# Routing positions and scattered stores moved to later steps of an attention and mixture-of-experts kernel

**Trace summary.** One profiled execution on the slowest core, in us unless ns is written; L12 is line 12 of the kernel. 1 busy time (PEld: TensorE's weight loads), 2 busy tenths in 40 slices (PEclk: granted clock), 3 DMA queues, 4 the chain that ended last, 5 costly groups with the idle time before them and its releaser, 6 DMA issues.

```text
span 828.4 us, 19775 instructions
## 1 busy us (share of the span) xinstructions
PE 752.9 (91%) x5787; PEld 434.2 (52%) x5788; DVE 477.3 (58%) x1466; ACT 466.0 (56%) x882; POOL 320.3 (39%) x445
## 2 busy tenths in 40 slices
PE   6889999999999999999998789999999999999930
PEld 3323333433333433333433225888999999999920
DVE  2566566787666687666787886356543333333334
ACT  2768667568567568658557574333343434344318
POOL 2132122042545042546042564234655443344435
PEclk9999999999999999999999999999999999999975
DMA  6003700010103010102010105487999888788757
GB/s 164 1 2 102 255 2 1 1 53 27 52 15 115 1 53 27 51 10 97 2 51 1 53 34 182 120 212 177 246 266 273 216 216 211 213 201 212 171 143 295
DMA packets 68109, 93.69 MB, mean 113 GB/s; under 512 B 9696, under 2 KB 45376, under 8 KB 67904
## 3 DMA queue, kind: packets, MB, share of 16 engines
q1 hardware_dynamic: 53344, 73.77, 27.9%
q0 software_dynamic: 13296, 17.83, 11.7%
q10 hardware_dynamic: 1392, 1.12, 0.5%
HBM read 65.30 MB, written 27.41 MB: 112 GB/s over the span
## 4 chain that ended last, share of the span: by engine, by line
PE 73%; DVE 9%; ACT 6%; issue 4%; DMA 3%; POOL 3%; SPq 1%; DVEq 0%; ACTq 0%; POOLq 0%
PE scores L699 16%; PE scores L784 14%; PE scores L795 14%; PE acc L719 12%; ACT p_sb L835 5%; PE scores L633 3%; PE misc L650 3%; DVE p_sb L1127 2%; PE misc L627 2%; PE scores L772 2%; PE misc L638 2%; DMA x_scratch<-x_in,dest 2%; PE misc L607 1%; DVE fst L1332 1%; POOL expert_in_scratch L1368 1%
## 5 line engine op out<-in xcount | busy, mean ns | idle before, releaser
L835 ACT ACTIVATE p_sb<-scores 128x1024 f32<-128x1024 f32 (+3 forms) x384 | 295.2, 815 | 145.2 <-PE scores L699 145.1
L1127 DVE TENSOR_SCALAR p_sb<-p_sb 128x1024 f32<-128x1024 f32 (+3 forms) x384 | 226.8, 603 | 110.3 <-ACT p_sb L835 106.6
L1349 POOL TENSOR_SCALAR_AFFINE_SELECT p_sb<-p_sb 128x256 f32<-128x256 f32 x256 | 111.7, 448 | 313.7 <-DVE p_sb L1127 313.7
L699 PE MATMUL scores<-heads 32*128 32x512 f32 (+3 forms) x1536 | 178.2, 532 | 22.3 <-ACT p_sb L835 19.4
L1401 POOL DMA_INDIRECT x_scratch<-x_in,dest x71 | 110.1, 1551 | 150.9 <-DMA x_scratch<-x_in,dest 71.4
L936 ACT ACTIVATE x_t<-scores,b_t 128x128 f32<-128x128 f32 x284 | 81.2, 368 | 148.4 <-PE scores L784 145.3
L719 PE MATMUL acc<-p_sb,v_aug 128*17 128x512 f32 (+3 forms) x1536 | 161.0, 491 | 0.0
L784 PE MATMUL scores<-x_t,w_sb 128*128 128x128 f32 x1136 | 139.6, 276 | 0.4 <-ACT x_t L927 0.4
L795 PE MATMUL scores<-w_sb,x_t 128*128 x568 | 134.5, 380 | 0.2 <-ACT x_t L936 0.2
L784 PEld LDWEIGHTS scores<-x_t,w_sb 128*128 128x128 f32 x1136 | 133.6, 193 | 0.7 <-ACT x_t L927 0.6
L1280 DVE TENSOR_TENSOR x_t<-scores,b_sb 128x256 f32<-128x256 f32 x71 | 30.1, 425 | 153.6 <-PE scores L795 119.7
(11 more groups left out here) (168 smaller groups left out, 549.8 us busy)
## 6 DMA issues: line engine op xcount, KB each, us to landing
w_sb<-in_L_ffn_W_dram SPq DMA_DIRECT2D x79, 512.0 KB, 4.7
kr<-expert_in_scratch SPq DMA_DIRECT2D x36, 130.0 KB
latent<-expert_in_scratch SPq DMA_DIRECT2D x35, 130.0 KB
x_scratch<-z SPq DMA_DIRECT2D x4, 1024.0 KB, 4.5
p_sb<-x_scratch SPq DMA_DIRECT2D x8, 512.0 KB, 6.9
out_dram<-p_sb SPq DMA_DIRECT2D x8, 512.0 KB, 2.6
x_in<-in_L_attn_x_dram SPq DMA_DIRECT2D x12, 256.0 KB, 3.1
z<-in_L_attn_x_dram SPq DMA_DIRECT2D x3, 1024.0 KB, 5.5
```

The source lines that it names most:

```text
L699: mm = nc.tensor.matmul(scores[:, SCORES_AT[b, u + j // 2] % S_SLOTS, j % 2, o:CHUNK], heads[rows, g % 2, 1, kt * P:(kt + 1) * P], heads[r ...
L835: nc.scalar.activation(p_sb[:, u % P_SLOTS, :, o:CHUNK], scores[:, SCORES_AT[b, u] % S_SLOTS, :, o:CHUNK], ACT.Exp, scale=SCALE).then_inc( ...
L1127: nc.vector.tensor_scalar(pp, pp, EXP_LO, EXP_HI, ALU.max, ALU.min).then_inc(s_clip, 1)
L1349: nc.gpsimd.affine_select(out=pp, in_=pp, compare_op=ALU.is_ge, fill=0.0, base=0, pattern=[[0, 2], [1, P]], channel_multiplier=-1).then_in ...
```

**Old kernel.**

- time, median of 3 runs (lowest to highest): 828.72 us (828.22 to 829.04)
- the profiled execution: its time, its span: 830.15 us, 828.4 us
- TensorE (PE) busy: 752.9 us, 91%
- VectorE (DVE) busy: 477.3 us, 58%
- ScalarE (ACT) busy: 466.0 us, 56%
- GpSimd (POOL) busy: 320.3 us, 39%
- chain that ended last, by engine: PE 73%; DVE 9%; ACT 6%; issue 4%; DMA 3%; POOL 3%

**Computes.**

```python
scores = jnp.clip(jnp.einsum('bhqd,bhkd->bhqk', Q, K), -80.0, 80.0)      # 16 heads, d_qk = 24
weights = jax.nn.softmax(jnp.where(causal, scores, -jnp.inf) / jnp.sqrt(jnp.float32(d_qk)), axis=-1)
x = _layernorm(x + (weights @ V, heads joined) @ W_O)
probs = jax.nn.softmax(x @ Wg)                     # 8 experts
topk_p, topk_i = jax.lax.top_k(probs, 2)
y[e] = relu(x @ W1[e] + b1[e]) @ W2[e] + b2[e]     # for the tokens of expert e
x = _layernorm(x + sum over the two experts of topk_p * y[e])
```

**Change tried.** The loads, positions and row fields of the previous batch go from steps 50 to 53 to steps 56 to 59, behind the projections' evacuations at steps 53 and 55. The table's ten stages start at step 60 instead of 56. Of the first eight scattered stores, which sat at steps 56 to 63, four stay at 60 to 63 and four go to steps 72, 74, 76 and 78, which are narrow diagonal steps of the last group; the other eight stay at 80 to 87. No instruction is added or taken away.

```diff
-RSTD_AT, NORM_AT, ROUTE_AT, EXP_AT, GATES_AT, POS_AT = 20, 22, 44, 46, 47, 50
-PLAN_AT, PLAN_EVERY, PLAN_STAGES = 56, 3, 10
+RSTD_AT, NORM_AT, ROUTE_AT, EXP_AT, GATES_AT, POS_AT = 20, 22, 44, 46, 47, 56
+PLAN_AT, PLAN_EVERY, PLAN_STAGES = 60, 3, 10
 LAST_JOBS = {3 * PER_G + 16: ("at", 0), 3 * PER_G + 18: ("at", 1)}
-SCATTER_AT = list(range(56, 64)) + list(range(80, 88))
+SCATTER_AT = [60, 61, 62, 63, 72, 74, 76, 78] + list(range(80, 88))
```

**Outcome.** The edit hardly moved the run time (-0.34%).

The changed kernel is faster by 0.34%: the ratio of its time to that of the kernel before, run beside it, is 0.9966 (95% interval 0.9952 to 0.9981). The medians are 827.75 us (825.43 to 829.83, 12 runs) and 829.61 us for the kernel before (828.22 to 834.48, 12 runs). The profiled execution took 827.26 us with a span of 825.5 us, 2.9 us under that of before.

The account below looks back on a forecast made before the run. The prediction took TensorE to bound the attention part; 4.9 us of waits gone less 1 us for late masks gave 3.9 us, from 828.72 to 824.8 us, range 822.9 to 828.4.

Parts of the forecast that it names:

- these waits, 4.9 us: Three waits of TensorE's second projection, third group, for VectorE's evacuation of the first would vanish, worth up to 4.9 us.
- that the stores' end would cost nothing: Table moved four steps: its last instruction at 494.07 came well ahead of the scattered store at 499.32, so no cost.
- 1 us for late masks: Fourth batch: four scattered stores between GpSimd's masks make masks late for the value products; 1 us taken off.
- The strongest objection: Late clips and stores delay masks beyond six steps in all three batches, 6.6 us, about 830.4 us; slower: chance 0.08.

**Why the prediction was right about the direction and the waits, and where it missed.**

**The main cause.** In the kernel before, TensorE's second projection of the third group waited for VectorE to evacuate the first (to move its result out of the tile `scores`), once in each of three batches, because VectorE had the previous batch's loads and positions in its queue ahead of it. The prediction named these waits, 4.9 us, and expected them to vanish. They did, with 0.4 us of small waits behind them: the last scores of attention started 5.2 us earlier (499.6 instead of 504.8 us). It is VectorE's order that does it: with the loads, positions, row fields and table moved and the stores left in place the three waits vanished too, and with the stores alone moved they stayed at 4.9 us and the kernel was slower than before by 0.39% (0.18 to 0.61).

**The step that failed: that the stores' end would cost nothing.** The first expert tiles' rows are loaded when the table of tiles and the scattered stores are complete. The prediction held the table's last instruction against a late store (at 499.32 us; the last one starts at 500.64), rightly found that the stores come later, and put no cost on the stores' own end. There was one. With four stores put between the masks, GpSimd began the store of step 80 4.1 us after that step's scores instead of 2.1, the last store moved 3.7 us where TensorE moved 5.2, and the third expert tile then waited 3.0 us for its rows instead of 0.9. So 2.1 us were given back, where the prediction had nothing. That the moved stores do this by themselves is shown by the kernel in which they alone were moved: the last store started 1.8 us later than before, and the third tile waited 2.6 us. With the first four weight loads issued ahead of the wait for the stores, the third tile's wait was gone and the changed kernel took 823.52 us, 0.74% (0.56 to 0.92) under the kernel before, against 0.34% (0.19 to 0.48) without that edit.

The store's line in the timeline misleads here: the record of the last store in the changed kernel ends 0.96 us after its start, yet the chain shows the store's data releasing the row loads only 2.65 us after that start. The Trainium skill, page "Perfetto Trace Analysis", section "DMA Instruction — SWDGE (GPSIMD)", says that the recorded end of such an instruction is the end of descriptor generation and not of the data movement; this trace agrees, by 0.96 us for the record against 2.65 us to the release.

**The other term that failed: 1 us for late masks.** The prediction took off 1 us in the fourth batch for value products that wait for masks. In the changed kernel there is no such wait: GpSimd's lag stayed within the six steps between scores and value product. The lag had to be followed further, to the stores at the end of the batch, where no such slack is left. The two errors lie on opposite sides: the attention part gave 5.2 us instead of 3.9, and 2.1 us were given back behind it, for 2.9 us in the profiled span, against the 3.9 us forecast. That the sum came within about 1 us is in part luck.

**The strongest objection.** The prediction's way to the other side was masks delayed in all three batches by more than the six steps hide. It did not happen in the changed kernel, but masks can come too late in this kernel, and the moved stores are what prevents it: with loads and positions late and the stores left at steps 56 to 63, eight in a row, TensorE waited 4.2 us for masks, 3.0 us of them in the fourth batch, and the kernel was 0.24% (0.08 to 0.39) slower than before. Each part of the change alone cost time; the gain is that of both together.

**What stays open.** In that last run TensorE's granted clock stood at its lower level (1.2 of 2.4 GHz) for about 7 us in the fourth batch, from 477.5 us on, while TensorE waited 3.0 us for masks; the kernel before has a stretch of about 3.5 us there, and so has the changed one. By an estimate from TensorE's busy time in these stretches that is some 1.4 us of the run's loss. Why the stretch was longer is open: a wait as long, the 3.0 us for rows in the changed kernel, was followed by none (1.00 from 505 to 530 us).

**What to carry to other kernels.**

An in-order engine that is 58% busy can still stop the busiest engine, if small work that nobody waits for stands in its queue ahead of an evacuation that somebody does wait for: look for the wait, and move the small work behind it. When work on another engine is spread to make room, follow its lag up to the last transfer that hangs on it, since slack within a stage (six steps here) says nothing of the next stage's start. And when only some of the transfers at a stage's start hang on the late work, as the rows did here and the weights did not, issue the others ahead of the wait.

**What the runs showed of the hardware.**

In a row of eight, a scattered store costs GpSimd 1.35 to 1.5 us from start to start (0.96 to 1.48 us recorded and 0.30 us to the next), so the row takes over 10 us of an engine whose masks take 0.41 us each. And it was not expected that early weight loads would delay the stores' completion. With the four weight loads issued around the last store in the changed kernel, the first row load was issued 6.35 us after that store's start (503.14 after 496.79) instead of 3.70 us (500.64 after 496.94), and SyncE, which issues these loads, was done with the weights and still waited 2.3 us for the stores. With the same edit on the kernel before it was 5.95 us (506.74 after 500.79) instead of 3.58 us (504.22 after 500.64). In the changed kernel it still paid, since no weight load then stood between the row loads.
